# A graph network's attention stage: masks in two comparisons, the clamp on ScalarE, registers loaded a visit ahead

**Profiler page.** One profiled execution on the slowest core, in us unless ns is written; L12 is line 12 of the kernel. 1 busy time (PEld: TensorE's weight loads), 2 busy tenths in 40 slices (PEclk: granted clock), 3 DMA queues, 4 the chain that ended last, 5 costly groups with the idle time before them and its releaser, 6 DMA issues. The chain is left out here.

```text
span 9635.5 us, 148504 instructions
## 1 busy us (share of the span) xinstructions
PE 5277.9 (55%) x37721; PEld 4676.9 (49%) x38033; DVE 5573.5 (58%) x18424; ACT 2440.8 (25%) x8016; POOL 6481.2 (67%) x6790
## 2 busy tenths in 40 slices
PE   6677777777713333333334777777773333333334
PEld 5555555556513333333334777777773333333333
DVE  6899999999862222222236888888884222222223
ACT  2466666666540000000013333333332000000001
POOL 2566666666527777777744777777772777777774
PEclk6899999999955555555557888888886555555556
DMA  5222222222132222222222222222223222222223
GB/s 195 57 49 49 48 49 49 49 49 49 43 86 53 53 53 53 53 53 53 53 71 78 59 60 59 59 60 59 59 59 97 53 53 53 53 53 53 53 53 104
DMA packets 485154, 587.47 MB, mean 61 GB/s; under 512 B 234979, under 2 KB 363559, under 8 KB 485069
## 3 DMA queue, kind: packets, MB, share of 16 engines
q0 software_dynamic: 227104, 500.09, 20.3%
q1 hardware_dynamic: 257742, 86.41, 3.6%
q10 hardware_dynamic: 224, 0.10, 0.0%
HBM read 520.64 MB, written 65.45 MB: 61 GB/s over the span
## 5 line engine op out<-in xcount | busy, mean ns | idle before, releaser
L471 POOL DMA_INDIRECT s_rows<-table,s_slots x3328 | 3162.0, 950 | 1095.6 <-issue 1003.9
L1329 PE MATMUL s_pagg<-s_hot,s_rows 128*128 128x128 f32 x6656 | 1546.7, 426 | 2693.5 <-DMA s_rows<-table,s_slots 2693.5
L1329 PEld LDWEIGHTS s_pagg<-s_hot,s_rows 128*128 128x128 f32 x6656 | 1440.2, 328 | 2800.0 <-issue 2800.0
L471 POOL DMA_INDIRECT a_rows<-table,a_slots x1664 | 1582.7, 951 | 783.4 <-issue 476.7
L471 POOL DMA_INDIRECT p_rows<-table,p_slots x1664 | 1582.3, 951 | 553.3 <-issue 506.9
L1498 PE MATMUL p_pagg<-p_hot,p_prod 128*128 128x128 f32 (+1 forms) x9984 | 1453.3, 318 | 545.6 <-issue 491.3
L1313 DVE TENSOR_TENSOR sums<-sums,s_pagg 128x128 f32 x416 | 120.1, 289 | 2799.3 <-PE s_pagg L1329 2799.3
L1498 PEld LDWEIGHTS p_pagg<-p_hot,p_prod 128*128 128x128 f32 (+1 forms) x9984 | 1418.5, 221 | 580.5 <-issue 580.5
L1098 DVE TENSOR_REDUCE a_tmax<-a_pz 128x4 f32<-128x512 f32 x1664 | 1132.5, 685 | 20.3 <-PE a_pz L908 9.1
L908 PE MATMUL a_pz<-a_partsT,a_pick 96*128 96x128 bf16 x6656 | 695.9, 230 | 168.4 <-DVE a_tmax L1098 114.3
L905 PE MATMUL a_pz<-a_ident,a_far 128*128 128x512 bf16 x1353 | 561.6, 415 | 217.4 <-DVE a_tmax L1098 123.9
(11 more groups left out here) (260 smaller groups left out, 7614.1 us busy)
## 6 DMA issues: line engine op xcount, KB each, us to landing
s_rows<-table,s_slots POOLq DMA_INDIRECT x3328
a_rows<-table,a_slots POOLq DMA_INDIRECT x1664
p_rows<-table,p_slots POOLq DMA_INDIRECT x1664
x<-n_xout SPq DMA_DIRECT2D x42, 448.0 KB
table<-n_hout SPq DMA_DIRECT2D x42, 448.0 KB
t_eft<-in_ef POOLq DMA_DIRECT2D x14, 960.0 KB
shx<-t_fac SPq DMA_DIRECT2D x14, 960.0 KB, 5.6
p_fac<-shx SPq DMA_DIRECT2D x208, 64.0 KB
```

The source lines that it names most:

```text
L471: g.indirect_dma_start(rows[:, r, t, 0:width], None, table, bass.IndirectOffsetOnAxis(slots[:, r * G + t:r * G + t + 1], 0)).then_inc(land ...
L1329: ins = pe.matmul(pagg[:, q, 0:P], rows[:, r, t, :], hot[:, q, t, :], start=(t == 0), stop=(t == G - 1))
```

**Starting point.**

| what | value |
|---|---|
| time, median of 3 runs | 9630.01 us (9628.3 to 9633.77) |
| time of the profiled execution | 9637.17 us |
| its span in the trace | 9635.5 us |
| VectorE (DVE) busy | 5573.5 us, 58% |
| GpSimd (POOL) busy | 6481.2 us, 67% |
| TensorE (PE) busy | 5277.9 us, 55% |
| ScalarE (ACT) busy | 2440.8 us, 25% |
| attention, 1500 to 2000 us: DVE, PE, POOL, ACT busy | 465.39, 379.62, 339.27, 304.12 us |
| granted TensorE clock there | 0.95 |
| attention, 700 to 2800 us: ACT idle before L1066, until TensorE's `ppT` was there | 175.9 us, in 171 visits |
| a table load of ScalarE elsewhere in the kernel | 1283 ns |

**Task.**

```python
Wh = (h @ W.T).reshape(N, H, D)
Wh_src, Wh_dst = Wh[src], Wh[dst]
attn = (jnp.concatenate([Wh_src, Wh_dst], axis=-1) * a[None]).sum(-1)
attn = jax.nn.leaky_relu(attn, negative_slope=0.2) + edge_feat @ W_e.T
max_v = jnp.maximum(jax.ops.segment_max(attn, dst, num_segments=N), -1e9)
exp_v = jnp.exp(attn - max_v[dst])
denom = jax.ops.segment_sum(exp_v, dst, num_segments=N)
alpha = exp_v / (denom[dst] + 1e-09)
agg = jax.ops.segment_sum(alpha[..., None] * Wh_src, dst, num_segments=N)
# then gelu, layer norm and, after that, three more layers
```

**Patch.** The masks are written by two instructions of 512 columns, each a comparison of two tensors that are broadcast, in place of eight of 128 columns with a scalar operand for each partition. They hold 0 and 1 now; -BIG is in the identity that TensorE multiplies them with, and ScalarE makes the one-hot matrices with `1 - x`. VectorE subtracts the other way round (`ms - attn`), ScalarE clamps the result with a Relu, and its Exp has a scale of -1; VectorE's clamp is left out. VectorE loads the registers of the next visit behind the seventh maximum of this one, into a pair of its own, and copies them at the start of the visit. The page's table is two entries longer, for the load behind the last visit. The other engines load their registers as before.

```diff
--- before.py
+++ after.py
@@ -174,10 +174,10 @@
         iotaf = psb("iotaf", [P, P])
         epsc = psb("epsc", [P, 1])
         meta = psb("meta", [1, 64], I32)
-        pairs = psb("pairs", [1, 2 * PG], I32)
+        pairs = psb("pairs", [1, 2 * PG + 2], I32)
         baseB = psb("baseB", [P, PG])
 
-        phase_visits(nc, dst, ident, iota, dstf, identf, iotaf, epsc, meta, sums, aux,
+        phase_visits(nc, dst, ident, iota, dstf, identf, iotaf, epsc, meta, pairs, sums, aux,
                      visit_base, visit_pair)
         env = (nc, dstf, src, identf, iotaf, epsc, meta, pairs, baseB, sums, aux, visit_base, visit_pair)
         with nc.sbuf_tensor("efw", [P, STEPS * EC * G * H], F32) as efw:
@@ -196,7 +196,7 @@
 
 
 
-def phase_visits(nc, dst, ident, iota, dstf, identf, iotaf, epsc, meta, sums, aux,
+def phase_visits(nc, dst, ident, iota, dstf, identf, iotaf, epsc, meta, pairs, sums, aux,
                  visit_base, visit_pair):
 
 
@@ -292,6 +292,7 @@
                 c = Chain(dve, chain)
                 v.memset(ones[:], 1.0)
                 v.memset(epsc[:], EPS)
+                v.memset(pairs[:, 2 * PG:2 * PG + 2], 0)
                 v.memset(st[:], 0.0)
                 v.memset(hi[:], 0.0)
                 c(v.memset(lo[:], 0.0))
@@ -400,7 +401,7 @@
         sp.sem_inc(self.page_done, 1)
         with sp.Fori(0, npages) as pg:
             sp.wait_ge(self.page_done, pg * users + 1)
-            sp.dma_start(self.pairs[:], self.visit_pair[ds(pg, 1), :]).then_inc(self.page_loaded, 16)
+            sp.dma_start(self.pairs[:, 0:2 * PG], self.visit_pair[ds(pg, 1), :]).then_inc(self.page_loaded, 16)
             sp.dma_start(self.baseB[:], self.visit_base[ds(pg, 1), :].to_broadcast([P, PG])).then_inc(self.page_loaded, 16)
             self.page(sp, pg, turn, 0)
 
@@ -436,6 +437,19 @@
             self.regs[eng, slot] = [eng.alloc_register(f"pair{k}_{self.nc.next_id()}") for k in range(2)]
         regs = self.regs[eng, slot]
         eng.load(regs, self.pairs[0:1, ds(i * 2, 2)])
+        return self.held(eng, slot)
+
+    def foresee(self, eng, i):
+
+        if (eng, "next") not in self.regs:
+            self.regs[eng, "next"] = [eng.alloc_register(f"pair{k}_{self.nc.next_id()}") for k in range(2)]
+        eng.load(self.regs[eng, "next"], self.pairs[0:1, ds(i * 2, 2)])
+
+    def taken(self, eng, slot):
+        if (eng, slot) not in self.regs:
+            self.regs[eng, slot] = [eng.alloc_register(f"pair{k}_{self.nc.next_id()}") for k in range(2)]
+        for to, since in zip(self.regs[eng, slot], self.regs[eng, "next"]):
+            eng.reg_mov(to, since)
         return self.held(eng, slot)
 
     def held(self, eng, slot):
@@ -987,7 +1001,7 @@
             @block.scalar
             def _(act):
                 a = nc.scalar
-                owns(act, "weighed wsd_ sdn_ hot_ hotT_ partsT_ wm_ sc ex aggden mput")
+                owns(act, "e2_ weighed wsd_ sdn_ hot_ hotT_ partsT_ wm_ sc ex aggden mput")
                 act.wait_ge(setup, 1)
 
                 def turn(now, mid, old, fin):
@@ -1021,12 +1035,12 @@
                         ev["phT_"].wait(act, v)
 
                         ev["mg"].wait(act, v - R)
-                        a.activation(hotT[:, r].rearrange("p t e -> p (t e)"), phT[:], ACT.Copy, scale=1.0 / BIG, bias=1.0)\
+                        a.activation(hotT[:, r].rearrange("p t e -> p (t e)"), phT[:], ACT.Copy, scale=-1.0, bias=1.0)\
                             .then_inc(ev["hotT_"].sem, 1)
                     if fin:
                         i, r, v = fin
                         ev["pagg_"].wait(act, v - 1)
-                        a.activation(hot[:], far[:, r], ACT.Copy, scale=1.0 / BIG, bias=1.0).then_inc(ev["hot_"].sem, 1)
+                        a.activation(hot[:], far[:, r], ACT.Copy, scale=-1.0, bias=1.0).then_inc(ev["hot_"].sem, 1)
                     if old:
                         i, r, v = old
                         q = r % 2
@@ -1043,9 +1057,13 @@
                         a.activation(wm[:], aux[0:H, ds(mid_node, P)], ACT.Copy).then_inc(ev["wm_"].sem, 1)
                     if old:
                         i, r, v = old
+                        ev["e1_"].wait(act, v)
+                        ev["ex"].wait(act, v - 1)
+                        a.activation(e2[:], e1[:], ACT.Relu).then_inc(ev["e2_"].sem, 1)
                         ev["e2_"].wait(act, v)
                         ev["pagg_"].wait(act, v - 2)
-                        a.activation(msg[:, q, :, D:DW], e2[:].rearrange("p (t h) -> p t h", h=H), ACT.Exp).then_inc(ev["ex"].sem, 1)
+                        a.activation(msg[:, q, :, D:DW], e2[:].rearrange("p (t h) -> p t h", h=H), ACT.Exp, scale=-1.0)\
+                            .then_inc(ev["ex"].sem, 1)
 
                         ev["ex"].wait(act, v)
                         for t in range(GV, G):
@@ -1070,7 +1088,7 @@
             @block.vector
             def _(dve):
                 v_ = nc.vector
-                owns(dve, "rel_ far_ zs_ z_ z2_ attn_ hi_ r1_ mid_ lo_ zred cmax_ mnew dm_ mhi_ mr1_ mmid_ mlo_ ms_ e1_ e2_ "
+                owns(dve, "rel_ far_ zs_ z_ z2_ attn_ hi_ r1_ mid_ lo_ zred cmax_ mnew dm_ mhi_ mr1_ mmid_ mlo_ ms_ e1_ "
                           "msg_ num1 num2 den1 den2")
                 c = Chain(dve, setup_chain)
                 c(v_.memset(pack[:], 0.0))
@@ -1082,7 +1100,7 @@
                 c(v_.tensor_copy(pick[:], id3[:].unsqueeze(2).to_broadcast([3 * GH, GH, P])))
                 c(v_.tensor_copy(identb[:], identf[:]))
                 c(v_.tensor_copy(iotab[:], iotaf[:]))
-                c(v_.tensor_copy(ident4[:], identf[:].unsqueeze(1).to_broadcast([P, H, P])))
+                c(v_.tensor_scalar(ident4[:], identf[:].unsqueeze(1).to_broadcast([P, H, P]), -BIG, None, ALU.mult))
                 dve.sem_inc(setup, 1)
                 by_head = lambda ap: ap.rearrange("p (t h) -> p t h", h=H)
 
@@ -1101,8 +1119,8 @@
                     def fars(t0, t1):
                         if now:
                             i, r, v = now
-                            for t in range(t0, t1):
-                                ins = v_.tensor_scalar(far[:, r, t, :], iotab[:], rel[:, r % 2, t:t + 1], -BIG, ALU.not_equal, ALU.mult)
+                            ins = v_.tensor_tensor(far[:, r, t0:t1], iotab[:].unsqueeze(1).to_broadcast([P, t1 - t0, P]),
+                                                   rel[:, r % 2, t0:t1].unsqueeze(2).to_broadcast([P, t1 - t0, P]), ALU.not_equal)
                             if t1 == G:
                                 ins.then_inc(ev["far_"].sem, 1)
 
@@ -1112,7 +1130,9 @@
                         _, fin_node = vis.held(dve, fr)
                     if now:
                         i, r, v = now
-                        tile, _ = vis.pair(dve, i, r)
+                        if isinstance(i, int) and i == 0:
+                            vis.foresee(dve, i)
+                        tile, _ = vis.taken(dve, r)
 
                         ev["zmm"].wait(dve, v - R)
                         ev["hot_"].wait(dve, v - R)
@@ -1167,16 +1187,13 @@
                     highest(3)
                     if old:
                         ev["ms_"].wait(dve, v)
-                        v_.tensor_tensor(e1[:], attn[:, r], ms[:], ALU.subtract).then_inc(ev["e1_"].sem, 1)
+                        ev["e2_"].wait(dve, v - 1)
+                        v_.tensor_tensor(e1[:], ms[:], attn[:, r], ALU.subtract).then_inc(ev["e1_"].sem, 1)
                     if now:
 
                         _, r1, v1 = now
                         ev["sg"].wait(dve, v1)
                         v_.tensor_reduce(by_head(zs[:]), by_part(pa), AX, ALU.add).then_inc(ev["zs_"].sem, 1)
-                    if old:
-                        ev["e1_"].wait(dve, v)
-                        ev["ex"].wait(dve, v - 1)
-                        v_.tensor_single_scalar(e2[:], e1[:], 0.0, ALU.min).then_inc(ev["e2_"].sem, 1)
                     highest(4)
                     if now:
                         wait_landed(dve, landed, r1, v1)
@@ -1188,6 +1205,7 @@
                         v_.scalar_tensor_tensor(out=z2[:], in0=z[:], scalar=0.2, in1=z[:], op0=ALU.mult, op1=ALU.max).then_inc(ev["z2_"].sem, 1)
                     highest(6)
                     if now:
+                        vis.foresee(dve, now[0] + 1)
                         ev["z2_"].wait(dve, v1)
                         v_.tensor_tensor(attn[:, r1], z2[:], efw[:, ds(tile * H, GH)], ALU.add).then_inc(ev["attn_"].sem, 1)
                     highest(7)
```

**Outcome.** The edit saved 1.6% of the run time.

The kernel takes 9478.65 us after the change (median of 4 runs, 9471.74 to 9482.65), beside 9629.15 us before in the same measurement: a ratio of 0.9842, with a 95% interval from 0.9825 to 0.9859, and 150.5 us less. The profiled execution's span is 9480.8 us, where it was 9635.5 us.

The account below looks back on a forecast made before the run. VectorE was taken to bound attention at about 11.2 us a visit. Masks 0.24, clamp 0.08 and registers 0.35 us sum to 0.67 us a visit, 139 us over 208 visits, giving 9490 us, range 9425 to 9555.

Parts of the forecast that it names:

- the three terms: VectorE's path in attention: masks 0.24 us, clamp 0.08 us, register load 0.35 us saved a visit, 0.67 us in sum.
- the registers' term: Start of a VectorE visit: of 0.51 us idle for issue, 0.35 us saved by loading behind the seventh maximum.
- the masks': VectorE's mask writing: two wide comparisons in place of eight masks, by start-to-start distance, save 0.24 us a visit.
- The clamp's term: VectorE's clamp moved to ScalarE: 0.08 us a visit saved, by distance, not its duration of 0.17 us.
- The bound behind it: GpSimd's gathers in attention: about 1.2 us a visit to be had from VectorE before they bind.
- The gathers' floor: GpSimd's gathers without the wait for VectorE: 9.9 us a visit, which the predicted saving stops short of.
- the feared two loads: Rival on ScalarE: clamp needs another table, two 1.28 us loads a visit, about 9710 us; slower given 0.04.

**Why the prediction was right, and where its terms were off.**

The forecast was 9490 us, by 139 us less; 9478.65 us was measured, 150.5 us less. The bound and the direction hold, but two of the three terms were mis-sized, in opposite directions: the registers' by about 0.15 us a visit too small, the masks' by about 0.12 us too large. Over 208 visits that is some 31 us against 25 us, so that the sum came as near as it did partly by luck.

**The main cause: VectorE's register load left the uncovered edge of the visit.** With that part alone the kernel took 9516.67 us beside 9626.59 us, 110 us less of the 150.5. With the whole change, but the load issued as VectorE's last instruction of the visit, it took 9619.52 us. What the load is hidden under decides, and not that it is made for the next visit. The trace shows how. The load occupies VectorE's queue, which hands the engine its instructions, for 529 ns. The load of one visit of the kernel before:

```profile
L438 DVEq TENSOR_LOAD <-pairs x1: 533/533/533, 1511.6 to 1511.6; - x1
```

It began at 1511.6 us, as the last weighing did (1511.62 us), and that weighing covers only 0.47 us up to the next possible start. Behind the load, register operations and waits went on until the next operation started at 1512.57 us: nearly 1.0 us in a row beside 0.47 us of work. With the load gone, the part that stays, between 0.4 and 0.5 us, fits under the weighing: of 168 visits after the change, 126 have no idle time there. A load of the kernel after, and VectorE around it:

```profile
L446 DVEq TENSOR_LOAD <-pairs x1: 526/526/526, 1508.1 to 1508.1; - x1
```

```profile
1507.60 0.68 DVE L1116 TENSOR_REDUCE a_tmax<-a_pz 128x4 f32<-128x512 f32 x1
1508.20 0.18 DVE L1205 SCALAR_TENSOR_TENSOR a_z<-a_z 128x32 f32<-128x32 f32 x1
1508.30 0.68 DVE L1116 TENSOR_REDUCE a_tmax<-a_pz 128x4 f32<-128x512 f32 x1
1508.90 0.18 DVE L1210 TENSOR_TENSOR a_attn<-a_z,efw 128x32 f32<-128x32 f32 x1
```

The load begins while the sixth maximum is under way, and is over at about 1508.65 us, before the seventh, which starts at 1508.30 us, is. The operation behind it starts 0.60 us after the seventh maximum, as behind the sixth. So the engine had about 0.8 us of work at hand when this load began, and 0.47 us at the visit's edge.

**The step that failed here** was the size of the registers' term. The prediction took back 0.35 us of 0.51 us of idle time a visit, since register moves, waits and the loop's branch would stay. They do stay, but under the last weighing most of them are covered too: from the last weighing to the next visit's first operation it was 1.064 us and is 0.606 us, and that first operation's own distance fell from 0.232 to 0.190 us, 0.50 us together, 104 us over 208 visits. The 0.51 us was a mean of two kinds of visit: 128 had 0.36 us of idle time there, and the 42 with the loop's branch, one in four, had 0.98 us. Of 168 visits after, only the 42 with the branch keep any, 0.46 us each, 19.3 us together.

**The masks were sized twice too high.** The prediction read 0.73 us for four masks from one visit's timeline and set 0.60 us for an instruction of 512 columns against it, with 0.24 us a visit saved. The 0.60 us holds. The 0.73 us belonged to the first group of masks in one visit. The second group of the same visit took 0.65 us, and over 71 visits the means of the two groups are 0.69 and 0.65 us, where an instruction of 512 columns takes 0.61 and 0.60 us. Over 70 visits the stretch with all the masks took 1.480 us, and takes 1.368 us with the masks alone: 0.11 us. With the masks alone the kernel took 9610.65 us, 16 us less, where 50 us were forecast.

**The clamp's term was right.** It was priced at 0.08 us a visit by its distance, not at its duration of 0.17 us. The distance from the subtraction to the fifth maximum fell from 0.371 to 0.295 us, and with the clamp alone the kernel took 9614.29 us, 12 us less. ScalarE took in the clamp, 212 ns a visit there, and VectorE's idle time before its weighings of 128 columns is 0.6 us over 342 of them, so that the exponents came in time. Between 1000 and 2000 us, in the middle of attention, ScalarE loads no table, so the feared two loads of 1.28 us a visit for the clamp's function did not come.

**The bound behind it was nearer than predicted.** The gathers' floor was put at 9.9 us a visit. After the change GpSimd is busy 757.7 us and in issue 226.4 us over 1000 us and 96 visits, 10.25 us a visit, with 16.8 us of waiting for VectorE left. The visit takes 10.42 us, so VectorE still sets the time, but only 0.17 us is left before the gathers bind. The floor has risen because the gathers became longer, from 951 to 989 ns in the mean, 0.30 us over the eight of a visit, and that is mainly the wide masks' doing, as the last section shows.

**A faster TensorE is not the cause.** Its granted clock rose from 0.95 to 0.99 between 1500 and 2000 us, but VectorE hardly waits for it: its idle time before the maxima was 15.1 us over 172 visits and is 10.9 us over 170, less than 0.03 us a visit.

**What to carry to other kernels.**

Price an engine's idle time for issue by its queue: put the load's time and the register operations in a row, and set them against the work that the engine does meanwhile. Then move the load to where the engine has long instructions ahead of it, and not just earlier: with the load placed last in the visit, 7 us of the 150.5 us were gained. Merging short instructions saves their distances from start to start, read as a mean over many visits, since one visit's timeline was off by more than the whole saving.

**What was not expected of the hardware.**

The wide masks slow GpSimd's gathers. From the timelines of both engines, 1000 to 1800 us, the mean duration of an indirect transfer's instruction on GpSimd, for those that lie over a mask of VectorE by more than 0.05 us and for all others:

```
kernel         over a mask     others
before         0.953 us (118)  0.950 us (455)
masks alone    1.157 us (100)  0.947 us (480)
after          1.130 us (137)  0.944 us (478)
```

In the kernel after, all 91 that took over 1.05 us lie over a mask, but some of them had started under a weighing. The timeline of GpSimd after, beside VectorE's masks of that visit:

```profile
1500.28 0.94 POOL L485 DMA_INDIRECT a_rows<-table,a_slots  x1 [0.30 <-DVE a_msg L1229]
1501.53 1.09 POOL L485 DMA_INDIRECT a_rows<-table,a_slots  x1 [0.30 <-issue]
1502.92 0.94 POOL L485 DMA_INDIRECT a_rows<-table,a_slots  x1 [0.30 <-issue]
```

```profile
1501.11 0.69 DVE L1122 TENSOR_TENSOR a_far<-a_iotab,a_rel 128x512 bf16<-128x512 bf16 x1
...
1501.86 0.68 DVE L1122 TENSOR_TENSOR a_far<-a_iotab,a_rel 128x512 bf16<-128x512 bf16 x1
```

The second gather starts under the first mask and ends 0.82 us after that mask does. The eight narrow masks, with one tensor and a scalar for each partition, did nothing of the kind. But the wide masks are not alone in it: VectorE's weighing, a multiplication of two tensors in SBUF, lengthens the gathers in the same way. With the registers alone loaded ahead, and so with narrow masks, one gather and the weighing beside it:

```profile
711.63 1.25 POOL L485 DMA_INDIRECT a_rows<-table,a_slots  x1 [0.30 <-issue]
```

```profile
711.51 0.55 DVE L1228 TENSOR_TENSOR a_msg<-a_rows,a_msg 128x384 f32<-128x384 f32 x1
```

This gather too ends 0.82 us after the weighing. The mean duration of all gathers between 700 and 2400 us, by what VectorE has under way 0.13 us after the gather's start:

```
kernel           wide mask       weighing        narrow mask     all else
before           -               1.045 us (60)   0.949 us (165)  0.946 us (993)
registers alone  -               1.131 us (102)  0.948 us (129)  0.946 us (1045)
masks alone      1.364 us (107)  0.960 us (85)   -               0.946 us (1041)
after            1.158 us (196)  1.043 us (153)  -               0.945 us (953)
```

No gather of the last two columns took over 1.0 us. Who comes first decides. In the kernel after, 195 gathers of the first two columns started when the mask or the weighing was under way already, and 185 of them end 0.80 to 0.83 us after it, so that a gather becomes the longer, the more of VectorE's instruction is left. Of the 154 that started up to 0.13 us ahead of it, 136 were not lengthened.

The Trainium skill, page "SBUF — State Buffer", section "SBUF: two separate sides", says that VectorE and GpSimd share a pair of ports as an exclusive lock, which a VectorE instruction with two inputs in SBUF takes against a GpSimd operation that reads SBUF, and that whichever starts first has it for its whole instruction. The traces here agree, for the masks and for the weighing alike, with the 185 of 195 and the 136 of 154 gathers above. Before the change 37 of 1218 gathers took over 1.05 us, after it 195 of 1302. It costs no time as long as VectorE binds: with the masks alone the whole visit became 0.124 us shorter, and the masks' own stretch 0.112 us.

The load of two registers holds VectorE's queue for 529 ns. The Trainium skill, page "DMA: Bandwidth & Descriptors", section "Latency and other measured facts", gives such a load a floor of about 600 ns; the traces here are below it, with 523 ns as the least on VectorE.
